# Running the router's first seven steps inside the attention's last seven

**Profiler page.** The page is one execution under the profiler, slowest core; times in us unless marked ns, Lnnn a source line. Parts: engine busy times, 40 slices in busy tenths (PEclk is TensorE's granted clock), DMA queues, the critical chain, the costliest instruction groups (busy, mean ns, idle before and its releaser), DMA issues.

```text
span 735.6 us, 18163 instructions
## 1 busy us (share of the span) xinstructions
PE 629.0 (86%) x4372; PEld 524.8 (71%) x4373; DVE 447.6 (61%) x1612; ACT 303.1 (41%) x635; POOL 428.1 (58%) x496
## 2 busy tenths in 40 slices
PE   6999999999878676766429999999999999994685
PEld 5788667778656565655318888888888888883553
DVE  3866378888739777777743445545445445443574
ACT  0122455655527666565403333343333333331122
POOL 2666376676712777777751555555655566555243
PEclk9999999999959999998968999999999999998799
DMA  8996276555531443332235676866776655552894
GB/s 293 368 298 204 72 191 174 154 133 145 145 116 59 125 136 129 125 119 99 104 122 151 229 233 182 267 181 227 216 236 205 185 161 162 165 158 87 326 398 174
DMA packets 85817, 133.36 MB, mean 181 GB/s; under 512 B 13584, under 2 KB 65040, under 8 KB 85776
## 3 DMA queue, kind: packets, MB, share of 16 engines
q1 hardware_dynamic: 39792, 66.23, 29.2%
q10 hardware_dynamic: 32544, 29.81, 13.9%
q0 software_dynamic: 13440, 36.83, 13.8%
HBM read 134.21 MB, written 54.83 MB: 257 GB/s over the span
## 4 chain that ended last, share of the span: by engine, by line
PE 53%; issue 18%; POOL 16%; DMA 4%; DVE 4%; ACT 3%; SPq 1%; ACTq 0%; POOLq 0%; DVEq 0%
PE bank L1302 20%; PE bank L1318 9%; PE bank L1280 5%; PE bank L1104 5%; POOL dispatched_rows L516 5%; POOL shared L496 5%; PE bank L1243 3%; POOL rs L467 3%; PE bank L1310 2%; POOL sc L504 2%; ACT dsp L638 2%; PE bank L1122 2%; PE bank L1213 1%; DMA dispatched_rows<-dsp,desti 1%; DMA xe<-dispatched_rows 1%
## 5 line engine op out<-in xcount | busy, mean ns | idle before, releaser
L526 POOL DMA_INDIRECT expert_rows<-shared,ids x172 | 165.1, 960 | 132.2 <-DVE shared L1063 99.5
L1302 PE MATMUL bank<-shared,pr 128*128 x688 | 164.6, 383 | 0.0
L1302 PEld LDWEIGHTS bank<-shared,pr 128*128 128x128 f32 x688 | 125.2, 192 | 14.1 <-issue 0.4
L1053 DVE TENSOR_SCALAR kept_ids<-xe,lowest,cst 128x1 uint32<-128x1 uint32 x172 | 39.1, 269 | 149.6 <-ACT pr L653 141.8
L516 POOL DMA_INDIRECT dispatched_rows<-dsp,desti x108 | 106.8, 989 | 31.8 <-issue 30.9
L467 POOL TENSOR_TENSOR rs<-ve,minus_half 128x1 f32<-128x1 f32 x72 | 50.0, 696 | 90.7 <-DVE ve L734 89.3
L647 ACT ACTIVATE pr<-bank 128x512 f32<-128x512 f32 x86 | 51.4, 598 | 90.6 <-PE bank L1280 88.0
L1318 PE MATMUL bank<-shared,pr 128*128 x344 | 88.4, 380 | 0.0
L653 ACT ACTIVATE pr<-bank 128x256 f32<-128x256 f32 x86 | 33.0, 384 | 101.7 <-PE bank L1302 101.7
L1280 PE MATMUL bank<-cst,xe 128*128 128x128 f32 x344 | 52.7, 277 | 10.8 <-DMA xe<-dispatched_rows 10.8
L1318 PEld LDWEIGHTS bank<-shared,pr 128*128 128x128 f32 x344 | 58.7, 190 | 4.5
(11 more groups left out here) (171 smaller groups left out, 1166.9 us busy)
## 6 DMA issues: line engine op xcount, KB each, us to landing
shared<-w_moe SPq DMA_DIRECT2D x172, 384.0 KB
xe<-dispatched_rows ACTq DMA_DIRECT2D x172, 129.0 KB
shared<-expert_rows SPq DMA_DIRECT2D x18, 768.0 KB, 5.9
dispatched_rows<-xe SPq DMA_DIRECT2D x65, 129.0 KB, 2.9
shared<-patches_t SPq DMA_DIRECT2D x18, 384.0 KB, 5.1
shared<-patches SPq DMA_DIRECT2D x18, 384.0 KB, 5.6
shared<-v_rows SPq DMA_DIRECT2D x96, 72.0 KB
expert_rows<-shared,ids POOLq DMA_INDIRECT x172
```

What stands on the lines that cost most here:

```text
L526: pool.indirect_dma_start(ys, bass.IndirectOffsetOnAxis(ap=ids2[:, u, i:i + 1], axis=0), ye[:, u, i, :], None).then_inc(y_sent[u], 16)
L1302: last = pe.matmul(banks[2 + u % 2][:, i * 2 * INTER:(i + 1) * 2 * INTER], xeT[:, u % 2, i, c, :], w[:, c * 2 * INTER:(c + 1) * 2 * INTER] ...
```

**Old kernel.**

| what | us |
| --- | --- |
| median of 3 runs | 738.41 |
| the profiled execution's own time | 737.71 |
| its span | 735.6 |
| TensorE busy in the span | 629.0 |
| VectorE busy | 447.6 |
| GpSimd busy | 428.1 |
| ScalarE busy | 303.1 |
| mean granted clock of TensorE | 0.952 |

**Reference program.**

```python
h = tok(x)                      # 64 images x 36 patches of 768 -> D=256, LayerNorm before and after the projection
# attention: 16 heads of 16, half of them rotated, causal, half with a decay by distance
s = einsum('bhqd,bhkd->bhqk', q, k) * 16 ** -0.5 + bias
a = einsum('bhqk,bhkd->bhqd', softmax(s), v) @ w_o
h = layernorm(h + a)            # 2304 rows
# router: 64 experts in 8 groups
scores = sigmoid(h @ gate_w.T) + gate_bias
scores *= mask of the 4 groups with the best maximum
w, i = top_k(scores, 6);  w /= w.sum() + 1e-8
routed = sum over the 6 of  w * (silu(h @ eg[i].T) * (h @ eu[i].T)) @ ed[i].T
shared = (silu(h @ sg_w.T) * (h @ su_w.T)) @ sd_w.T
out = layernorm(h + shared + routed)
```

**Patch.** The attention's walks end after step 31 on every engine (`hold=True`), and the functions of its seven last steps stand at the head of the router's lists: `last_pair` maps the router's step to the pair whose turn it is. The first eight router steps are unrolled for this (`peel=OPEN`). TensorE no longer waits for the end of the attention, only for the last rotation's products (`q_mul`). Since both stages now use banks 2 to 7 in the same steps, TensorE gets waits for the other stage's reads of banks 2 to 5 and, before the first use of bank 6 by the shared expert, for the last `biased`. ScalarE issues the loads of the first two tiles' attention rows and residual rows after its own step 31; SyncE stores the last pairs and loads the other tiles. `tmp` and one of the two `kexp` buffers change places in SBUF.

```diff
@@ -42,6 +42,8 @@
 TRI = 3
 GROUPS = -(-HEADS // TRI)
 SETUP = PAIRS
+LAST = IMAGES // 2
+OPEN = 2 * PAIRS
 VW = DH + 1
 ROWS_AT_ONCE = 2
 PACK = HALF // ROWS_AT_ONCE
@@ -244,12 +246,11 @@
         vs, _n = carve(_n, [A_SLOTS, D], "u n")
         hTs, _n = carve(_n, [A_SLOTS, DC, P], "u c n")
         assert _n <= SHARED_W
-        kexp0, _n = carve(2 * PACK * CT, [2, PACK, CT], "a h t")
+        kexp1, _n = carve(0, [2, PACK, CT], "a h t")
+        kexp0, _n = carve(_n, [2, PACK, CT], "a h t")
         vrep, _n = carve(_n, [PAIRS, 2, D], "r i d")
         vbd, _n = carve(_n, [PAIRS, 2, HEADS, VW], "r i h w")
         assert _n <= SHARED_W
-        tmp, _n = carve(0, [4, CT], "n t")
-        assert _n <= 2 * PACK * CT
         sc = sb("sc", [P, 2, HEADS, SEQ])
         mx = sb("mx", [P, 2, HEADS])
         pr = sb("pr", [P, 4, GROUPS * TRI * SEQ])
@@ -279,7 +280,8 @@
         desti = sb("desti", [P, 2, TOPK], U32)
         ids = sb("ids", [P, TILES, TOPK], U32)
         acc = sb("acc", [P, TILES, D])
-        kexp = [kexp0, acc[:, :, :].rearrange("p t d -> p (t d)")[:, 0:2 * PACK * CT].rearrange("p (a h t) -> p a h t", a=2, h=PACK)]
+        kexp = [kexp0, kexp1]
+        tmp = acc[:, :, :].rearrange("p t d -> p (t d)")[:, 0:4 * CT].rearrange("p (n t) -> p n t", n=4)
 
         tb = sb("tb", [P, 6, EXPERTS])
         tb2 = sb("tb2", [P, 6, 2, EXPERTS])
@@ -325,10 +327,18 @@
 
             return (TILES - u + E_SLOTS - 1) // E_SLOTS
 
+        def last_pair(step, behind):
+
+            def late(t, n, u):
+                k = t + behind if isinstance(t, int) else IMAGES
+                if k < IMAGES // 2:
+                    step(k, k // (2 * PAIRS), k % (2 * PAIRS))
+            return late
+
         def walk_pairs(eng, steps, before=()):
 
 
-            walk(eng, IMAGES // 2, steps, 2 * PAIRS, before=before)
+            walk(eng, IMAGES // 2, steps, 2 * PAIRS, before=before, hold=True)
 
         def table_rows(s):
             return table[0:1, s * 2 * T_COLS:(s + 1) * 2 * T_COLS] if isinstance(s, int) else table[0:1, bass.ds(s * 2 * T_COLS, 2 * T_COLS)]
@@ -388,8 +398,8 @@
 
 
             def load_c(t, n, u):
-                if isinstance(t, int) and t < 2:
-                    pairs = -(-(t + 1) * P // (2 * SEQ))
+                if isinstance(t, int) and t <= OPEN:
+                    pairs = -(-(t + 1) * P // (2 * SEQ)) if t < OPEN else LAST
                     for k in range(min(4, pairs)):
                         sp.wait_ge(a_stored[k], 32 * -(-(pairs - k) // 4))
                 wait(sp, S["a_turned"], t - 1)
@@ -397,22 +407,14 @@
                 wait(sp, S["r_sum"], t - 1)
                 sp.dma_start(hi[:, u, :], rows_of(h_dram, t)).then_inc(h_in[u], 16)
 
-            def store_last(t, n, u):
-                if isinstance(t, int) and t == IMAGES // 2 - 1:
-                    load_c(0, 0, 0)
-                    load_c(1, 0, 1)
-                store_a(t, n, u)
-
-            walk_pairs(sp, [(load_v, 0), (store_last, SETUP + 3), (set_pads, 0)])
+            walk_pairs(sp, [(load_v, 0), (store_a, SETUP + 3), (set_pads, 0)])
             sp.dma_start(sent[SPARE:SPARE + P, :], xe[:, 0, 0, :]).then_inc(S["pads_out"], 16)
-            for u in range(4):
-                sp.wait_ge(a_stored[u], 16 * 2 * CHUNKS * PAIRS // 4)
-
-            def load_rest(t, n, u):
-                if not isinstance(t, int) or t >= 2:
-                    load_c(t, n, u)
-
-            walk(sp, TILES, [(load_rest, 0)])
+
+            def load_next(t, n, u):
+                if not isinstance(t, int) or 1 <= t < TILES - 1:
+                    load_c(t + 1, n + u, 1 - u)
+
+            walk(sp, TILES - 1, [(last_pair(store_a, LAST - SETUP - 3), 0), (load_next, 0)], peel=OPEN)
 
 
             sp.wait_ge(S["slots_set"], 1)
@@ -516,7 +518,7 @@
                     pool.indirect_dma_start(sent, bass.IndirectOffsetOnAxis(ap=desti[:, u, j:j + 1], axis=0),
                                             dsp[:, u, j, :], None).then_inc(rows_sent[u], 16)
 
-            walk(pool, TILES, [(power("r_var", "r_rstd", ve, rs), 1), (send, 5)])
+            walk(pool, TILES, [(last_pair(shift, LAST - SETUP), 0), (last_pair(mask_v, LAST - SETUP), 0), (power("r_var", "r_rstd", ve, rs), 1), (send, 5)], peel=OPEN)
 
 
             def send_y(s, v, u):
@@ -605,6 +607,12 @@
             walk_pairs(act, [(spread_k, 0), (pT_out, SETUP + 2), (exps, SETUP)], tail)
 
 
+            for k in range(4):
+                act.wait_ge(a_stored[k], 32)
+            for t in range(2):
+                act.dma_start(ai[:, t, :], rows_of(a_dram, t)).then_inc(a_in[t], 16)
+                act.dma_start(hi[:, t, :], rows_of(h_dram, t)).then_inc(h_in[t], 16)
+
             def aT_out(t, n, u):
                 act.wait_ge(S["a_turned"], t + 1)
                 wait(act, S["wo_mm"], t - 1)
@@ -637,7 +645,8 @@
                 row = acc[:, bass.ds(t, 1), :] if not isinstance(t, int) else acc[:, t:t + 1, :]
                 act.activation(dsp[:, u, :, 0:D], row.to_broadcast([P, TOPK, D]), ACT.Copy).then_inc(S["h2_copied"], 1)
 
-            walk(act, TILES, [(h2T_out, 2), (aT_out, 0), (keep_h2, 2), (gate_out, 2), (shared_silu, 3), (copy_h2, 4)])
+            walk(act, TILES, [(last_pair(pT_out, LAST - SETUP - 2), 0), (h2T_out, 2), (aT_out, 0), (keep_h2, 2), (gate_out, 2), (last_pair(exps, LAST - SETUP), 0),
+                              (shared_silu, 3), (copy_h2, 4)], peel=OPEN)
 
 
 
@@ -785,8 +794,6 @@
                     return
                 mul, done, out = (("k_mul", "k_rot", krot[:, :]), ("q_mul", "q_rot", qT[:, u // PAIRS, 0, :]))[r - 1]
                 part = tmp[:, 2 * (r - 1):2 * r, :]
-                if isinstance(t, int) and c == 0:
-                    dve.wait_ge(S["x_stats"], 2 * TILES)
                 wait(dve, S[done], c)
                 for k, table in enumerate(("cos", "sin")):
                     dve.tensor_tensor(images(part[:, k, :]), images(banks[k][:, 0:CT]), per_image(const[table]), ALU.mult).then_inc(S[mul], 1)
@@ -1036,7 +1043,7 @@
 
             dve.wait_ge(S["counts_start"], 1)
             dve.wait_ge(S["ids_made"], 1)
-            walk(dve, TILES, [(r_sum, 1), (add_bias, 3), (r_start, 1), (group_max, 3), (r_aggr, 1), (group_top, 3), (r_eps, 1),
+            walk(dve, TILES, [(last_pair(soft, LAST - SETUP), 0), (last_pair(divide, LAST - SETUP - 3), 0), (r_sum, 1), (add_bias, 3), (r_start, 1), (group_max, 3), (r_aggr, 1), (group_top, 3), (r_eps, 1),
                               (count, 4), (group_index, 3), (shared_add, 6), (table_rows_out, 5), (group_equal, 3), (place_all, 4), (group_mask, 3),
                               (r_norm, 1), (mask_scores, 3), (place_chosen, 4), (top, 3), (shared_multiply, 4), (top_index, 3),
                               (place_sum, 4), (top_sum, 3), (top_equal, 3), (top_eps, 3), (table_tiles, 4), (finish_rows, 4), (table_columns, 4), (choose, 3), (top_inverse, 3)])
@@ -1171,6 +1178,9 @@
             def turn(t, n, u):
                 pe.wait_ge(S["exped"], t + 1)
                 wait(pe, S["pT_out"], t)
+                if isinstance(t, int) and t > LAST - 4:
+                    pe.wait_ge(S["h2T_out"], t - LAST + 4)
+                    pe.wait_ge(S["gate_sig"], t - LAST + 4)
                 for g in range(GROUPS):
                     w = TRI * SEQ
                     b, k = (2, g) if g < 4 else (3, g - 4)
@@ -1181,6 +1191,8 @@
                 pe.wait_ge(S["pT_out"], t + 1)
                 pe.wait_ge(S["v_masked"], t + 1)
                 wait(pe, S["attended"], t - 1)
+                if isinstance(t, int) and t > LAST - 3:
+                    pe.wait_ge(S["counted"], t - LAST + 3)
                 for g in range(GROUPS):
                     heads = min(TRI, HEADS - TRI * g)
                     k = heads * SEQ
@@ -1196,8 +1208,7 @@
 
 
             pe.wait_ge(S["late_in"], 16 * 4)
-            pe.wait_ge(S["attended"], CHUNKS * PAIRS)
-            pe.wait_ge(S["biased"], CHUNKS * PAIRS)
+            pe.wait_ge(S["q_mul"], 2 * CHUNKS)
 
             def turn_a(t, n, u):
                 pe.wait_ge(a_in[u], 16 * (n + 1))
@@ -1216,6 +1227,8 @@
             def turn_h2(t, n, u):
                 pe.wait_ge(S["h2_ready"], t + 1)
                 wait(pe, S["h2T_out"], t)
+                if isinstance(t, int) and t < 4:
+                    pe.wait_ge(S["pT_out"], LAST - 3 + t)
                 for c in range(DC):
                     last = pe.transpose(banks[2][:, c * P:(c + 1) * P], h2[:, u, c * P:(c + 1) * P], ident)
                 last.then_inc(S["h2_turned"], 1)
@@ -1231,6 +1244,8 @@
 
                 pe.wait_ge(S["chosen"], t + 1)
                 wait(pe, S["counted"], t - 1)
+                if isinstance(t, int) and t < 4:
+                    pe.wait_ge(S["attended"], LAST - 3 + t)
                 pe.matmul(banks[4 + u][:, 0:EXPERTS], const["before"], chosen[:, u, :], start=True, stop=True)
```

(4 more changed lines are left out.)

**Outcome.** New time over old: 0.996, so close to no change.

The kernel after took 736.44 us, the kernel before 739.71 us (medians of 20 runs each). The ratio is 0.996, with a 95% interval of 0.9947 to 0.9973: 0.4% and 3.3 us less, where 8 us were forecast. The profiled execution after has a span of 733.5 us (before 735.6).

A forecast was written before the change was run, and what follows sets the result against it. The router's first send, behind the attention's drain and first load, was taken to set the end: 20 - 10 - 2 - 3 + 3 = 8 us less, so 730.5 us, 8 times in 10 between 724.5 and 736.5.

The forecast's parts named there:

- The direction and the stage: Whole kernel: faster, by 8 us, its end moving by as much as the router's first send of dispatched rows.
- the likeliest outcome: Whole kernel: faster by over 1%, chance 0.52; within 1% had 0.38, slower by over 1% 0.10.
- What leaves the chain: Between attention and router: starting router step 0 with attention step 32 removes about 20 us of drain and load latency.
- the price of the loads: Router step 0, shared with the attention: the first load's landing costs 2 us again.
- TensorE's work: Shared steps: the drain's TensorE work, some 12 us at full clock, comes back as 10 us; about 2 fall into waits.
- ScalarE and handoffs: Shared steps: ScalarE alternates exponential and sigmoid, and every step has new handoffs; 3 us come back, a guess.
- a higher clock: Stretch from 210 us, at clock 0.50 before: TensorE doesn't fall idle and runs near full clock, about 3 us won.
- The other terms: Shared steps, besides the load: 10 us for TensorE, 3 us for ScalarE and handoffs, less 3 us for the clock.
- The way to the other side: Shared steps: in lockstep, seven take as long as both stages did, plus extra ScalarE work; about 741 us, no separate chance.

**Why the prediction was wrong.**

- **The direction and the stage were right.** The forecast was that the kernel's end moves with the router's first send of rows. The time from first to last send is 144.7 us before and 144.4 us after, and the kernel is faster, by 3.3 us (736.44 against 739.71 us, ratio 0.996, 0.9947 to 0.9973). The forecast was 8 us, and the likeliest outcome was put at over 1%.
- **What leaves the chain was about right.** The forecast had 20 us of drain and load latency. Measured were 21.8 us from the scores of pair 28, which open the attention's last seven steps, to the first router work.
- **The step that failed is the price of the loads.** The forecast gave them 2 us, the latency of one load, inside the first shared step. In all it let 12 us come back (10 for TensorE's work, 2 for the load, 3 for ScalarE and handoffs, less 3 for a higher clock); 17.5 us did, as the way from pair 28's scores to the first send is 41.1 us and the router alone took 23.6 us from its first work to the first send. With the waits for loads mended that way is 33.5 us. So the loads cost 7.6 us where 2 were forecast.
- **The main cause: the first router tiles' loads come late, and mending one wait uncovers the next.** TensorE could take the first tile only 3.9 us after ScalarE issued its load, stood idle for 3.3 us of them, and went on at a granted clock of 0.68 on average from 197 to 207 us, between the levels of 1.2 and 2.4 GHz. The third tile's load stood in SyncE's queue behind the attention's stores and zero rows and went out at 207.4 us, 16 us into the shared steps. SyncE issues seven DMAs a step in 3.8 us, the attention takes 3.6 us a step, and SyncE waited 0.6 us in 114 besides one wait at the start, so it never made up its lag: pair 24's rows were ready at 192.5 us and their store was issued at 202.0.
- **This is shown by taking the waits away.** With the zero rows written by 17 DMAs in place of 65, the same 133.37 MB, and the first two loads issued earlier, the changed kernel took 728.42 us (ratio to the kernel before 0.985, 0.9816 to 0.9884), 8.0 us less than as it was, and TensorE waited for no load in the shared steps. The earlier loads alone gave nothing (736.62 us): TensorE then waited 6.6 us for the third tile. So the early loads pay only when the queue is relieved as well.
- **The kernel before was held by the same queue.** With its zero rows grouped in the same way it took 734.10 us (0.993, 0.9905 to 0.9955). Its drain had 6.8 us of waits of VectorE for stores of attended rows, and none of them with grouped rows; the way from pair 28's scores to the first send fell from 45.3 to 40.0 us. The forecast read the drain as GpSimd's and TensorE's work and never asked how far behind the issuer was. With SyncE relieved in both, the change together with early first loads is worth 5.7 us (734.10 to 728.42).
- **The other terms came out right in sum.** Without the waits for loads the shared steps give back 33.5 - 23.6 = 9.9 us. The forecast without its load term is 10 + 3 - 3 = 10 us; the 23.6 us of the router alone hold its slow start at a clock of 0.50, so the 3 us won by the clock belong into the comparison. How the 9.9 us divide among the three terms is not shown. ScalarE's part is small: a plain copy in place of the last four exponentials takes away three table loads of 1.28 us, and with them 1.6 us at most up to the first send, and nothing that the timing could tell (734.90 us, ratio 0.9959, 0.9931 to 0.9987).
- **The way to the other side did not come.** The lockstep of all seven steps was priced at 741 us. Sharing only three of the seven steps, with early loads, took 735.29 us (0.9954, 0.9923 to 0.9984), no different from seven. Lockstep has a share in the last step before the first send: GpSimd's reciprocal root stands in order ahead of the send and waits for the variance, which VectorE works out behind its division of pair 30. That stretch is 4.7 us, and 2.6 in the router alone.
- **Not settled.** How the 8.0 us divide between the queue and the early loads: the two were mended together in the kernel that was timed, and the kernel with fewer zero-row DMAs alone was not run. With the zero rows moved into the router, which costs time elsewhere (742.23 us in all), that move alone took 3.3 us off the way to the first send and the early loads 3.1 more, each in one trace. Part of the 3.3 us lies in the wait for the first tile, whose load ScalarE issues: it fell from 3.3 to 1.5 us.

The Trainium skill, in "DMA: Bandwidth & Descriptors", section "Issuing engines are not separate DMA queues", says that issuing from several engines "will only save the time on the sequencer it takes to initiate the DMA, which is usually small relative to the DMA itself". For one DMA the trace agrees: a write of zero rows takes 0.35 us of SyncE's queue and 3.2 us to land. For this queue as a whole it isn't small, as the issues of one step, 3.8 us, are as long as the step.

**What to carry to other kernels.**

Before two stages are overlapped, look at the queue that issues their loads as at an engine of its own: an issuer that hardly ever waits has no slack, although it counts as busy nowhere. It need not slow the stage that it serves (from the first pair's scores to pair 28's the kernel before took 100.1 us with 65 zero-row DMAs and with 17), but the next stage gets its loads only when the queue comes to them. Mending the first wait alone shows nothing if the same queue owes the next load; follow each load to the time of its issue, not only to its landing. Take away issues (one DMA with a wider pattern) rather than move the transfers: moved beside a stage that waits for its own DMAs to land, the same bytes cost more than the freed queue brought (742.23 us, against 736.44 where they were).

**What was not expected of the hardware.**

- One DMA issued by SyncE takes about 0.35 us of its queue and, with what stands between, some 0.54 us (seven in 3.8 us on average; 3.7 us near the end of the attention). A DMA with four times the bytes, to four places with a broadcast source, took 0.39 us of the queue.
- 65 writes of zero rows of 129 KB, 8.4 MB, beside the sends (DMA share 0.69 in place of 0.36) made the sends' stage 8 us longer (152.4 against 144.4), with the same 0.96 us for each send on GpSimd: what grew are the waits for the sends to land, 20.9 us in place of 0.9 for VectorE and 15.0 in place of 6.1 for ScalarE. The stage's granted clock was also lower, 0.83 in place of 0.88; which of the two came first isn't shown, but TensorE waited for VectorE there (18.5 us for the chosen experts, 2.3 before the move).
- A change of ScalarE's table costs 1.28 us, and the exponential starts 0.02 us behind it (212.12 + 1.28, then 213.42). The page "ScalarE: Activation LUTs" of the Trainium skill, section "What ACT_TABLE_LOAD costs", has 1283 ns for the load, which agrees, and some 1380 ns of drain besides, which these rows don't show.
